# Graph attention chain on one core: GpSimd makes half of the packed score rows, VectorE reads packed q in five parts

## The chip, the cores and the metric

The kernel runs on one core of one Trainium2 chip. The metric is device microseconds of one execution; the median of three runs of the kernel before is 13883.3 us.

## What is computed

Eight graphs of 2048 nodes with 128 features go through four layers, each followed by `x = layernorm(x + layer(x))`. Layers 0, 2 and 3 are normalised graph convolutions (adjacency scaled by inverse square roots of its row sums on both sides, times x, times a 128x128 weight, plus a bias). Layer 1 is an attention without a product of queries and keys:

```
# layer 0:  out = (d * (adj + I) * d) @ x @ W.T + b
# layer 1
mask  = where(adj > 0, 0, -1e22)
q, k  = x @ WQ, x @ WK
h     = relu(q[:, None, :, :] + k[:, :, None, :])      # every pair of nodes, 128 channels
score = einsum("bijd,d->bij", h, p)
x     = layernorm(x + softmax(score + mask) @ x)
# layers 2 and 3: as layer 0, with |adj + I| and with no added I
```

The rectified sum over 128 channels for each of 8 x 2048 x 2048 pairs of nodes is nearly all of the work.

## The kernel before, in words

Channels lie on the 128 partitions, the 2048 nodes j on the free axis. For one node i one instruction makes a row, 128x2048: relu(q + k_i). TensorE then sums a row over its partitions with signs of p as weights, and writes into the four banks of `score`. A block is 128 nodes i, so a graph (a batch) has 16 blocks and the kernel 128. A block is made in 32 groups (places g = 0 to 31); a group has four rows, which TensorE takes together, 32 output partitions for each.

There are two sorts of rows. An "A" row is made by ScalarE in float32 from `q_of` (L861). A packed row holds for each node two half-precision words in one 32-bit word, is made with one maximum over `pairs_of` (L1110), and takes TensorE two passes of half-precision matmuls (L1269, `unit_window`), where an A row takes one of float32 (`sign_window`). The list `KIND` gives 12 of the 32 groups to ScalarE (2, 5, 7, 10, 13, 15, 18, 21, 23, 26, 29, 31) and 20 to VectorE. Each sort has a ring of two groups: a maker waits on `rows_used` until TensorE is through with the group two before, TensorE waits on `rows_ready`. GpSimd makes one packed row of nearly every block (`row`, group 1, beside VectorE's `masked_scores`) and one more in blocks with a step (`sum_row`, group 30, beside `sum_layer`). In blocks with units VectorE makes one or two packed rows of ScalarE's groups 18 and 7 (`lent_rows`, L1090).

Around the rows of block n every engine has side work at written-out places:
- of the block before: `masked_scores` (L1048: adds the mask to the four banks and takes the maximum), the exponential on ScalarE (L833), transposes and products on TensorE (L1154, L1242), and `norm_inputs`, `att_root` (GpSimd), `att_out` for the residual layer norm;
- units: in the first nine blocks of seven of the eight batches the adjacency of a later batch is transposed half a row tile at a time, with copies and sums on ScalarE (L769, L779, L782);
- steps: one 512-node step of layer 2 (blocks 2 to 5), 3 (blocks 6 to 9) or 0 (blocks 10 to 13): 16 tiles of pieces on TensorE (L1183), `scale_nodes`, `add_bias`, `sum_layer`, `norm_layer` on VectorE, `layer_root` on GpSimd.

So of the 128 blocks 42 hold units and a step, 42 a step alone, 21 units alone and 23 neither. Ahead of them an opening turns the first adjacency and runs layer 0 of the first batch; behind them a closing runs layers 2 and 3 of the last one. The order on each engine is the order of the program; SP issues all DMAs in one order of its own.

## Time and profile before

| | us |
|---|---|
| median of three runs (13880.59 to 13886.01) | 13883.3 |
| span of the profiled execution | 13883.0 |
| busy: TensorE / VectorE / ScalarE / GpSimd | 12956.7 / 13327.1 / 12942.7 / 1095.3 |
| opening, 128 blocks, closing | 188.3, 13515.4, 179.3 |

The program launches once, so the profiled span is the run but for 0.3 us. Three engines are busy for 93% to 96% of it, so the share alone does not say which one sets the pace; that is read by block. TensorE's granted clock is 0.989 on the mean.

### The profile page before, as it was taken

What the parts mean: (1) busy time and instruction counts of PE and PEld (TensorE: products, weight loads), DVE (VectorE), ACT (ScalarE), POOL (GpSimd) and SP (SyncE); (2) the same over time, 40 slices, a digit from 0 to 9 for tenths busy, and PEclk for the clock granted to TensorE, in tenths of its full rate; (3) what the DMA queues carried; (4) which work ended last, traced back from release to release, by engine and by line L of the source; (5) the groups of instructions that cost most, each with busy time, mean ns of one, the idle gap of its engine ahead of it and who ended that gap; (6) DMA issues with size and microseconds to landing.
All of it is one profiled execution on the core that took longest, in us unless ns stands there. A gap on an engine that the chain in (4) does not pass through costs nothing.

```text
span 13883.0 us, 318102 instructions
## 1 busy us (share of the span) xinstructions
PE 12956.7 (93%) x143877; PEld 5442.7 (39%) x143877; DVE 13327.1 (96%) x14041; ACT 12942.7 (93%) x8528; POOL 1095.3 (8%) x706
## 2 busy tenths in 40 slices
PE   7889989999899999999999998999989999899988
PEld 3333434443344333444334443344434444333333
DVE  7999999999999999999999999999999999999995
ACT  6999999999999999999999999999999999999994
POOL 0000000010000100010000100001100010000000
PEclk9999999999999999999999999999999999999999
DMA  4111112221122112221122211222112221011103
GB/s 144 52 46 49 50 58 84 89 63 44 61 90 90 59 37 74 86 87 56 44 72 86 84 59 37 77 87 84 59 36 82 84 80 58 32 49 52 43 12 111
DMA packets 680284, 918.70 MB, mean 66 GB/s; under 512 B 60432, under 2 KB 421904, under 8 KB 659472
## 3 DMA queue, kind: packets, MB, share of 16 engines
q1 hardware_dynamic: 678928, 898.35, 20.7%
q8 instruction: 1129, 18.50, 0.6%
q14 instruction: 227, 1.86, 0.0%
HBM read 705.23 MB, written 184.55 MB: 64 GB/s over the span
## 4 chain that ended last, share of the span: by engine, by line
DVE 56%; PE 34%; ACT 7%; issue 2%; DMA 1%; POOL 0%; SPq 0%; DVEq 0%; POOLq 0%; ACTq 0%
DVE big L1110 50%; PE score L1269 24%; ACT big L861 6%; PE acc L1183 5%; PE acc L1242 2%; PE turn L1154 2%; DVE att L1048 2%; DVE big L1090 1%; DVE gx L997 1%; DMA piece<-adj_turned 0%; DVE gx L976 0%; PE turn L1213 0%; DVE stats L984 0%; ACT q_pair L769 0%; DVE att L1037 0%
## 5 line engine op out<-in xcount | busy, mean ns | idle before, releaser
L1110 DVE TENSOR_SCALAR big<-q_pair,k_pair_cols 128x2048 f32<-128x2048 f32 x10029 | 12094.2, 1278 | 289.8 <-PE score L1269 272.4
L861 ACT ACTIVATE big<-q_f,k_cols 128x2048 f32<-128x2048 f32 x6060 | 11633.5, 1998 | 256.9 <-PE score L1269 247.5
L1269 PE MATMUL score<-big,unit_window 128*32 128x512 f16 x82592 | 5439.0, 394 | 750.3 <-DVE big L1110 716.7
L1269 PE MATMUL score<-big,sign_window 128*32 128x512 f32 x48480 | 5591.5, 595 | 69.2 <-ACT big L861 67.5
L1269 PEld LDWEIGHTS score<-big,unit_window 128*32 128x32 bf16 x82592 | 2308.1, 96 | 3952.0 <-DVE big L1110 1128.8
L1269 PEld LDWEIGHTS score<-big,sign_window 128*32 128x32 f32 x48480 | 1572.3, 110 | 3299.2 <-issue 2948.4
L1183 PE MATMUL acc<-piece,q_f 128*128 128x512 f32 x2944 | 1411.5, 602 | 18.1 <-DVE q_f L959 10.7
L668 POOL TENSOR_SCALAR att_var<-att_mom 128x1 f32<-128x1 f32 x128 | 73.4, 573 | 9809.0 <-DVE att_mom L1066 9809.0
L1183 PEld LDWEIGHTS acc<-piece,q_f 128*128 128x128 f32 x2944 | 503.1, 190 | 529.8 <-issue 470.2
L1242 PE MATMUL acc<-x,att_turned 128*128 128x128 f32 x4096 | 559.4, 280 | 0.0
L1242 PEld LDWEIGHTS acc<-x,att_turned 128*128 128x128 f32 x4096 | 504.1, 194 | 56.8 <-issue 56.8
L837 ACT ACTIVATE att_turned<-turn 128x512 f32<-128x512 f32 x512 | 299.6, 585 | 160.1 <-PE turn L1154 160.0
L769 ACT ACTIVATE q_pair<-turn 128x512 f32<-128x512 f32 x448 | 261.4, 584 | 146.7 <-PE turn L1154 146.6
L679 POOL TENSOR_SCALAR big<-q_pair,k_pair_cols 128x2048 f32<-128x2048 f32 x127 | 250.5, 1973 | 1436.5 <-DVE bank_max L1048 1436.5
L1154 PEld LDWEIGHTS turn<-ident,att 128*128 128x128 f32 x2048 | 220.3, 143 | 340.8 <-issue 335.8
L1154 PE MATMUL turn<-ident,att 128*128 128x128 f32 x2048 | 343.6, 291 | 3.8 <-ACT att L833 3.1
L1048 DVE CUSTOM_DVE_ANT_0 att<-score,att 128x512 f32<-128x512 f32 x512 | 323.1, 684 | 10.4 <-PE score L1269 10.3
L1154 PE MATMUL turn<-ident,q_pair 128*128 128x128 f32 x1920 | 296.7, 279 | 27.3 <-DMA q_pair<-in_adj_dram 20.3
L833 ACT ACTIVATE att<-att,neg_max 128x2048 f32<-128x2048 f32 x128 | 256.1, 2000 | 51.5 <-DVE neg_max L1052 51.5
L1154 PEld LDWEIGHTS turn<-ident,q_pair 128*128 128x128 f32 x1920 | 219.6, 142 | 122.8 <-issue 92.9
L691 POOL TENSOR_SCALAR big<-q_pair,k_pair_cols 128x2048 f32<-128x2048 f32 x84 | 165.6, 1971 | 1110.2 <-DVE gx L976 1110.2
L782 ACT ACTIVATE y_turned<-q_pair 128x1024 bf16<-128x1024 f32 x224 | 237.1, 1059 | 7.1
(95 smaller groups left out, 2876.3 us busy)
## 6 DMA issues: line engine op xcount, KB each, us to landing
piece<-adj_turned SPq DMA_DIRECT2D x1472, 256.0 KB, 2.7
att<-in_adj_dram SPq DMA_DIRECT2D x128, 1024.0 KB, 5.2
q_pair<-in_adj_dram SPq DMA_DIRECT2D x240, 512.0 KB, 4.5
adj_turned<-q_pair SPq DMA_DIRECT2D x224, 512.0 KB, 4.8
adj_turned<-big SPq DMA_DIRECT2D x16, 1024.0 KB, 13.5
q_f<-in_adj_dram SPq DMA_DIRECT2D x16, 512.0 KB, 5.4
gx<-in_x_dram SPq DMA_DIRECT2D x32, 256.0 KB, 4.0
q_kept<-q_pair SPq DMA_DIRECT2D x32, 256.0 KB, 3.7
```

What stands on the lines that cost most here:

```text
L679: pool.tensor_scalar(ring["D"][:, RANK[g] % RING * 4 + u, :], pairs_of(c + 1), 3.0e38, k_pair_cols[:, t % 2, QUAD * u + g:QUAD * u + g + 1 ...
L769: nc.scalar.activation(stage(c)[:, k * BANK:(k + 1) * BANK], turn[1][:], ACT.Copy).then_inc(turn_free[1], 1)
L782: nc.scalar.activation(unread, raw(c), ACT.Abs, accum_out=abs_part[:, u % 2, u // 2:u // 2 + 1]).then_inc(raw_abs_summed, 1)
L833: nc.scalar.activation(att[:], att[:], ACT.Exp, bias=neg_max[:], accum_out=row_sum[:]).then_inc(exp_ready, 1)
L837: nc.scalar.activation(att_turned[:, cc % 2, :], turn[0][:], ACT.Copy).then_inc(turn_free[0], 1)
L861: ins = nc.scalar.activation(ring["A"][:, RANK[g] % RING * 4 + u, :], q_of(c + 1), ACT.Relu, bias=k_cols[:, t % 2, QUAD * u + g:QUAD * u + ...
L1048: nc.vector.tensor_tensor_reduce(out=part, in0=score[:, cc, :], in1=part, scale=1.0, scalar=-3.0e38, op0=ALU.add, op1=ALU.max, accum_out=b ...
L1110: ins = nc.vector.tensor_scalar(ring["D"][:, RANK[g] % RING * 4 + u, :], pairs_of(c + 1), k_pair_cols[:, t % 2, QUAD * u + g:QUAD * u + g ...
L1154: ins = nc.tensor.transpose(turn[k][:, j * P:(j + 1) * P], src(j), ident[:])
L1183: nc.tensor.matmul(acc[1][:], scaled(c)[:, i, :], turned, start=(i == 0), stop=(i == T - 1)) \
L1242: ins = nc.tensor.matmul(acc[0][:, 0:D], att_turned[:, cc % 2, j * P:(j + 1) * P], x1[:, cc * PER + j, :], start=(cc == 0 and j == 0), sto ...
L1269: ins = nc.tensor.matmul(score[QUAD * u:QUAD * (u + 1), cc, :], (unit_window if pair else sign_window)[:, QUAD - 1 - g:2 * QUAD - 1 - g], ...
```

## The change

Packed rows are now made by VectorE and GpSimd together: in a packed group two rows each ("DDPP"), in two to four groups of a block one and three ("DPPP", `THIRD_ROWS`); the rows lent out of ScalarE's groups are GpSimd's. In blocks with units group 5 goes from ScalarE to the packed sort (`LEFT_OUT`). `THIN` asks for units in block 9, which has none, and so changes nothing. Counted over the program: VectorE 4864 rows (10113 before), GpSimd 5712 (211), ScalarE 5808 (6060).

Packed q lies in SBUF as five parts of 410 words at a pitch of 412, and is read as a 5x410 pattern by both engines, while a row is written as one run of 2050 words. The mask is loaded and read in the same five parts (two DMAs in place of one).

`scale_nodes`, `add_bias` and `degrees` go from VectorE to GpSimd (`diag_sizes` to ScalarE). The sums of a step stay in PSUM (`acc[0]`) until `norm_layer` has read them, so `project` and `weigh` wait for `layer_output` in place of `layer_summed`; the attention sum stays in `turn[0]`, so the first `turn_weights` of a block waits for `att_output`.

```diff
-        big = sb("big", [P, 8 * RING, N])
-        ring = {"D": big[:, 0:4 * RING, :], "A": big[:, 4 * RING:8 * RING, :]}
+        ring = {"D": sb("pair_rows", [P, 4 * RING, N + 2]), "A": sb("scalar_rows", [P, 4 * RING, N + 2])}
-        pair_bufs = [sb(f"q_pair_{i}", [P, N]) for i in range(2)]
+        pair_bufs = [sb(f"q_pair_{i}", [P, PARTS * PITCH]) for i in range(2)]
+        def in_parts(wide):
+            return wide[:].rearrange("p (c n) -> p c n", n=PITCH)[:, :, 0:PART]
         def pairs_of(b):
-            return pair_bufs[b % 2][:]
+            return in_parts(pair_bufs[b % 2])
+        att_sum = turn[0][:, 0:D]
+        THIRD_ROWS = {(True, True): (1, 25, 30), (True, False): (1, 25), (False, True): (1, 9, 25, 30), (False, False): (1, 25)}
+        LENT_ROWS = [(18, 3), (7, 3)]
+        def kinds(c, t):
+            return ["A" if g in SCALAR_GROUPS and (g != LEFT_OUT or not units_in(c, t)) else "D" for g in range(GROUPS)]
+        def makers(c, t, g):
+            if kinds(c, t)[g] == "A":
+                lent = LENT_ROWS[:1 if step_in(c, t) else 2] if units_in(c, t) else []
+                return "".join("P" if (g, u) in lent else "A" for u in range(P // QUAD))
+            if units_in(c, t) and t == SPARE_AT and g in THIN:
+                return "DDDP"
+            return "DPPP" if g in THIRD_ROWS[units_in(c, t), step_in(c, t)] else "DDPP"
...
+            def load_parts(wide, src, loaded):
+                whole = (PARTS - 1) * PART
+                sp.dma_start(in_parts(wide)[:, 0:PARTS - 1, :], src[:, 0:whole].rearrange("p (c n) -> p c n", n=PART)) \
+                    .then_inc(loaded, 16)
+                last = (PARTS - 1) * PITCH
+                sp.dma_start(wide[:, last:last + N - whole], src[:, whole:N]).then_inc(loaded, 16)
...
+            def rows_of(c, t, g):
                 n = block_of(c, t)
+                mine = [u for u in range(P // QUAD) if MAKERS[n, g][u] == "P"]
+                if mine:
...
+                    pool.wait_ge(rows_used[KINDS[n, g]], GROUP_NO[n, g] + 1)
+                    for u in mine:
+                        ins = pool.tensor_scalar(slot_row(n, g, u), pairs_of(c + 1), 3.0e38,
+                                                 k_pair_cols[:, t % 2, QUAD * u + g:QUAD * u + g + 1], ALU.min, ALU.max)
+                    ins.then_inc(rows_ready["P"], 1)
...
             def attention(c):
...
+                    side(c, place)
+                    rows_of(c, t, g)
+                    if g == ATT_ROOT_AT and (t > 0 or not one_of(c, FIRST)):
                         att_root(c * T + (T + t - 1))
...
             def sum_layer(c, name, s):
...
-                    ins = nc.vector.scalar_tensor_tensor(out=gx[:, t, :], in0=acc[0][:, j * P:(j + 1) * P],
-                                                         scalar=dis[name][:, t:t + 1], in1=gx[:, t, :],
+                    part = acc[0][:, j * P:(j + 1) * P]
+                    ins = nc.vector.scalar_tensor_tensor(out=part, in0=part, scalar=dis[name][:, t:t + 1], in1=gx[:, t, :],
                                                          op0=ALU.mult, op1=ALU.add)
...
             def mask(n):
-                dve.wait_ge(mask_loaded, n * 16 + 16)
-                nc.vector.tensor_scalar(att[:], att[:], 0.0, NEG_INF, ALU.is_le, ALU.mult).then_inc(mask_ready, 1)
+                dve.wait_ge(mask_loaded, n * 32 + 32)
+                nc.vector.tensor_scalar(att_wide[:, 0:N + 2], in_parts(att_wide), 0.0, NEG_INF, ALU.is_le, ALU.mult).then_inc(mask_ready, 1)
...
+                        dve.wait_ge(rows_used[KINDS[n, g]], GROUP_NO[n, g] + 1)
+                        for u in mine:
+                            ins = nc.vector.tensor_scalar(slot_row(n, g, u), pairs_of(c + 1),
                                                           k_pair_cols[:, t % 2, QUAD * u + g:QUAD * u + g + 1],
                                                           None, ALU.max)
                         ins.then_inc(rows_ready["D"], 1)
+                    if before and g == MASKED_AT[0]:
+                        masked_scores(n)
...
             def project(c, name, s):
...
-                    pe.wait_ge(layer_summed, n)
+                    pe.wait_ge(layer_output, n)
...
             def turn_weights(m, cc):
                 pe.wait_ge(turn_free[0], weight_use(m, cc) + AHEAD)
+                if cc == 0:
+                    pe.wait_ge(att_output, m + AHEAD)
...
             def score_rows(c, t, g):
...
+                n = block_of(c, t)
+                kind, who = KINDS[n, g], MAKERS[n, g]
+                for e in "ADP":
+                    if e in who:
+                        pe.wait_ge(rows_ready[e], made(e, n, g))
```

## Rows read from the trace of the kernel before

**Rows 1.** The profile's page, part 1: busy time, share, instructions of each engine.
```profile
PE 12956.7 (93%) x143877; PEld 5442.7 (39%) x143877; DVE 13327.1 (96%) x14041; ACT 12942.7 (93%) x8528; POOL 1095.3 (8%) x706
```
**Rows 2.** Busy time by stretch: opening, the 128 blocks, closing.
```profile
core 0: us, PE busy (x) PEld busy (x) DVE busy (x) ACT busy (x) POOL busy (x), PEclk, DMA share, GB/s
0.00:188.30 188.30, 118.73 (x485) 69.29 (x485) 87.25 (x178) 72.67 (x126) 14.93 (x18) 0.88 0.67 229
188.30:13703.70 13515.40, 12693.53 (x142992) 5311.66 (x142992) 13200.16 (x13715) 12860.72 (x8389) 1069.38 (x670) 0.99 0.20 62
13703.70:13883.00 179.30, 144.40 (x400) 61.79 (x400) 39.69 (x150) 9.26 (x14) 10.95 (x18) 0.95 0.64 200
```
**Rows 3.** Same view, one block each: units alone, neither, step alone, both.
```profile
3664.43:3768.77 104.34, 93.54 (x1085) 38.40 (x1078) 104.20 (x102) 101.82 (x72) 5.42 (x4) 0.98 0.26 79
5160.42:5261.04 100.62, 87.30 (x1084) 34.76 (x1080) 100.44 (x98) 97.35 (x57) 5.42 (x4) 1.00 0.12 42
4734.92:4841.75 106.83, 103.61 (x1134) 44.20 (x1128) 103.61 (x113) 98.47 (x59) 9.94 (x8) 1.00 0.19 60
4306.52:4413.62 107.10, 103.81 (x1142) 44.84 (x1140) 103.62 (x112) 105.05 (x75) 8.39 (x7) 1.00 0.32 96
```
**Rows 4.** Waits over the 128 blocks: who waited for whom, us in total, times, longest.
```profile
PE score L1269 <- DVE big L1110: 716.7, 577, 2.8
PE score L1269 <- ACT big L861: 67.5, 76, 2.0
DVE big L1110 <- PE score L1269: 272.4, 305, 2.7
```
**Rows 5.** Groups of instructions over the span: busy us, mean ns; idle before.
```profile
L1110 DVE TENSOR_SCALAR big<-q_pair,k_pair_cols 128x2048 f32<-128x2048 f32 x10029 | 12094.2, 1278 | 289.8 <-PE score L1269 272.4 <-DMA q_pair<-q_pair_kept 11.4
L861 ACT ACTIVATE big<-q_f,k_cols 128x2048 f32<-128x2048 f32 x6060 | 11633.5, 1998 | 256.9 <-PE score L1269 247.5 <-DMA q_f<-q_kept 8.9
L1037 DVE TENSOR_SCALAR att<-att 128x2048 f32<-128x2048 f32 x128 | 155.9, 1218 | 0.0
L966 DVE TENSOR_TENSOR gx<-gx,bias_layer 128x512 f32<-128x512 f32 x96 | 65.5, 682 | 0.1
L918 DVE TENSOR_REDUCE deg_part<-q_f 128x1 f32<-128x1024 f32 x16 | 19.4, 1212 | 2.1 <-DMA q_f<-in_adj_dram 2.0
```
**Rows 6.** VectorE's groups in the block with both: rows, and the bias.
```profile
L1110 DVE TENSOR_SCALAR big<-q_pair,k_pair_cols 128x2048 f32<-128x2048 f32 x79 | 95.5, 1277 | 3.3 <-PE score L1269 3.2
L1090 DVE TENSOR_SCALAR big<-q_pair,k_pair_cols 128x2048 f32<-128x2048 f32 x1 | 1.3, 1280 | 0.0
```
**Rows 7.** GpSimd's instructions over the span: duration ns, least / median / most.
```profile
L679 POOL TENSOR_SCALAR big<-q_pair,k_pair_cols x127: 1968/1971/2000, 294.3 to 13604.2; 128x2048 f32<-128x2048 f32 x127
L670 POOL TENSOR_TENSOR att_rstd<-att_var,minus_half x128: 567/2234/2277, 377.5 to 13715.5; 128x1 f32<-128x1 f32 x128
L664 POOL TENSOR_TENSOR rstd<-var_eps,minus_half x96: 1030/2258/2437, 106.4 to 13878.0; 128x4 f32<-128x4 f32 x96
L662 POOL TENSOR_SCALAR var_eps<-moments x96: 228/1270/1275, 106.1 to 13877.7; 128x4 f32<-128x4 f32 x96
```
**Rows 8.** Timeline at 6956.5 to 6963 us: GpSimd's row, VectorE beside it.
```profile
6958.63 1.98 POOL L679 TENSOR_SCALAR big<-q_pair,k_pair_cols 128x2048 f32<-128x2048 f32 x1 [17.68 <-DVE bank_max L1048]
6959.04 0.69 DVE L1048 CUSTOM_DVE_ANT_0 att<-score,att 128x512 f32<-128x512 f32 x1
6960.46 3.67 DVE L1110 TENSOR_SCALAR big<-q_pair,k_pair_cols 128x2048 f32<-128x2048 f32 x3
```
**Rows 9.** Timeline of TensorE in the block with both: float32 and packed groups.
```profile
4387.14 3.80 PE L1269 MATMUL score<-big,unit_window 128*32 128x512 f16 x64
4390.76 3.62 PE L1269 MATMUL score<-big,sign_window 128*32 128x512 f32 x32
4394.19 2.00 PE L1269 MATMUL score<-big,unit_window 128*32 128x512 f16 x32
```
**Rows 10.** Timeline of the closing: scaling, pieces, root and norm of one step.
```profile
13720.89 0.69 DVE L959 TENSOR_TENSOR q_f<-gx,dis_use 128x512 f32<-128x512 f32 x1 [4.48 <-DMA gx<-x_kept]
13745.19 10.91 PE L1183 MATMUL acc<-piece,q_f 128*128 128x512 f32 x22
13749.40 1.11 DVE L997 TENSOR_SCALAR gx<-gx,moments,rstd 128x128 f32<-128x128 f32 x4 [1.49 <-POOL rstd L664]
```
**Rows 11.** The page, part 6: DMA issues of the mask, us to landing.
```profile
att<-in_adj_dram SPq DMA_DIRECT2D x128, 1024.0 KB, 5.2
```

382 lines of the change are left out of this document (163 added, 219 removed).

## The prediction

> **What bounds the kernel now.** I read the busy shares first: VectorE 96%, TensorE and ScalarE 93% each, GpSimd 8% [rows 1]. Three engines so close cannot be told apart by a share over the whole span, so next comes the view by stretch: 13515 of the 13883 us lie in the 128 blocks, 105.6 us each [rows 2]. Then one block of each of the four types [rows 3]; the reader is to see which engine's busy time comes nearest to the block's length. With neither units nor a step it is VectorE, 100.4 of 100.6 us, with TensorE at 87.3. With units alone it is VectorE again, 104.2 of 104.3. With a step alone VectorE and TensorE tie at 103.6 of 106.8. With both, ScalarE leads at 105.1, TensorE and VectorE are within 1.5 us of it, and the block takes 107.1. The waits say the same from the other side: TensorE waits 717 us for VectorE's packed rows and only 68 for ScalarE's, and VectorE waits 272 us back [rows 4]. So VectorE is the bound, by 3 us over ScalarE and 13 over TensorE where nothing else is going on, and by nothing at all in the 84 blocks with a step, where TensorE stands right behind it. That is where most of an offload is lost: 84 of 128 blocks cannot go below TensorE's 102 to 104 us.
>
> These four blocks times their counts (21, 23, 42, 42) make 13,489 us, 0.2% under the 13,515 of the stretch, so they stand for it.
>
> **The price of a packed row.** VectorE: 12094.2 us / 10029 = 1.206 us from row to row, 1.278 us each by itself [rows 5]. A row has 2048 words, so this is 0.59 ns per word. The trace's other forms on VectorE go slower: from 512 elements (0.682 us, L966) to 1024 (1.212 us, L918) it is 1.035 ns per element [rows 5]. If the five-part pattern takes VectorE from two words a step to one, a row gains 1026 steps: 1.206 + 1026 x 1.035 ns = 2.27 us; from L918 alone, less the 0.07 us by which rows overlap, 2.20. I take 2.25. The other end is 1.21, no slowing at all.
>
> GpSimd: 1.97 us a row, least 1.968 and most 2.000 in 127 [rows 7]. These ran one at a time beside VectorE's L1048, which stayed at 0.69 us, and VectorE's next row appears only as GpSimd's ends [rows 8]. How rows follow each other there is not shown. Below, 1.97; above, I allow 2.3 (a gap of 0.1 to 0.3 us, or a price for the five parts). I take 1.97, the row's own.
>
> Why slow VectorE down? GpSimd's small operations show it: the same root of one element takes 0.57 us at least and 2.23 at the median, the same small addition 0.23 and 1.27 [rows 7]; the differences, 1.66 and 1.04 us, are one VectorE row and a part, the work that runs beside them. While VectorE makes rows at two words a step, GpSimd is held out. The Trainium skill, "SBUF — State Buffer", section "Who interferes with whom", says that the two engines share a port pair, that it is locked for a whole instruction, and that VectorE takes it only in its two-port modes or with two SBUF inputs; "VectorE: DVE Perf Modes", section "What auto-detection actually checks", wants the outermost counts of source and destination both even or equal. Here they are 5 and 2050, so by that rule VectorE goes at one element a step and lets GpSimd run; L1048, one SBUF input, agrees [rows 8]. No row of the trace has the five-part form itself.
>
> **The change, block by block.** VectorE now makes 80 rows a block less one or two of GpSimd's, plus lent ones: 81 (units), 79 (neither), 78 (step), 79 (both). In the block shown with both, 79 and a lent one stand, the edges of the stretch included [rows 6]. Taking the rows at 1.206 from VectorE's busy time [rows 3] leaves 6.5, 5.1, 9.5 and 8.3 us of other work. Out of that go the scalings (four at 0.68 in the units block shown) and the bias (0.68 [rows 5]) in blocks with a step. In comes the mask at one word a step, 1.22 to 2.25, and about 0.3 in step blocks for norms that read PSUM. After, with 40, 38, 36 and 39 rows at 2.25: units 90 + 4.9 = 94.9; neither 85.5 + 6.2 = 91.7; step 81 + 10.2 = 91.2; both 87.8 + 9.0 = 96.8.
>
> GpSimd makes 46, 42, 44 and 46 rows at 1.97: 90.6, 82.7, 86.7, 90.6. To that come the roots at their least, 0.8 us for the attention and 1.3 for a step [rows 7], and about two 128x512 operations of two inputs per step (scaling, bias). Nothing in the trace shows those on GpSimd; a quarter of a row is 0.5 us, a whole row 1.97, VectorE's own 0.68. I take 1.2. After: units 91.4, neither 83.5, step 91.4, both 95.3.
>
> ScalarE loses group 5 in blocks with units: four rows at 11633.5 / 6060 = 1.92 us [rows 5], 7.7 us. After: 94.1, 97.4, 98.5, 97.4.
>
> TensorE's rows stay but for group 5, which goes from a float32 group (3.62 us) to a packed one (3.80 / 2 = 1.90) [rows 9], 1.7 us less. After: 91.8, 87.3, 103.6, 102.1. The lent rows take what they took.
>
> The longest of each type: units 94.9 (VectorE), neither 97.4 (ScalarE), step 103.6 (TensorE), both 102.1 (TensorE). A block is longer than its busiest engine; now by 0.1, 0.2, 3.2 and 2.0 us [rows 3], least where one engine leads alone. After the change TensorE leads its second by 5 us in step blocks, but each packed group needs two makers, and the ring is still two groups deep. I add 1.5 us everywhere (ends 0 and 3.2). Blocks: 96.4, 98.9, 105.1, 103.6, that is 7.9 x 21 + 1.7 x 23 + 1.7 x 42 + 3.5 x 42 = 425 us less.
>
> **What is moved past queues.** GpSimd's queue now holds rows behind everything else it does. `scale_nodes` waits for loads and for `layer_output`, `layer_root` for VectorE's moments, `att_root` for its attention statistics; behind each stand GpSimd's rows, and TensorE waits for those. VectorE is at the same place in the program within the two groups of the ring, and waited for the same loads before without a row of note [rows 4]; so nothing, with a stall of one row (2 us) per step at the worst, which the 3.2 covers. `project` and `weigh` now wait for the norm, not the sum: the norm comes at place 40, the next `weigh` at place 42, `project` at 60; VectorE runs ahead of TensorE, so nothing. `att_out` comes one place later, before its reader by six groups. SP issues two DMAs for the mask; it lands in 5.2 us [rows 11] and has five groups, some 16 us.
>
> Opening and closing: the first scaling of three layers lies on the path (0.69 each [rows 10]; 1.2 on GpSimd, +1.6 us in all), the degrees are small operations in a row (+1). In the closing the norm ends by 13750.5 while the pieces run until 13756.1 [rows 10], so the new wait of `project` is hidden. I take +5 (0 to 15).
>
> Sum: 13883.0 - 425 + 5 = 13,463; the span is the run but for 0.3 us. Prediction 13,460 us, 3.0% less. With the margin at 0 or 3.2 us the same sum gives 13,270 to 13,680, its own range.
>
> **Rivals.**
>
> GpSimd becomes the bound (slower side). Point: a row that costs more than 2.12 us makes 46 rows + 4.7 exceed TensorE's 102.1 in blocks with both. At 2.2 us the blocks are 103.5, 98.9, 105.1 and 107.4, a gain of 118, so 13,770. From 2.24 the kernel is slower; at 2.3 the blocks are 108.1, 98.9, 107.4 and 112.0: 14,160. For it: 4 us is all the slack, and no two rows in a row were ever seen there. Against it: 127 rows within 32 ns [rows 7]. Chance 0.19: 0.11 between 2.12 and 2.24, 0.08 above.
>
> The two engines still shut each other out (slower; the change does not do what it says): the parts leave VectorE at two words a step, or GpSimd is held out at one as well. With rows of both in sequence, at 1.206 and 1.97, the blocks would be 144, 134, 139 and 146 us: 39.4 x 21 + 33 x 23 + 32.2 x 42 + 38.5 x 42 = 4,560 more, 18,440. The small operations [rows 7] show that the exclusion is real; [rows 8] speaks against it at one word a step. Chance 0.05.
>
> Nothing gained: pairing costs 3.3 us a block more than my 1.5, as when one of two makers is always late. Then 13,880. For it: the ties that now cost up to 3.2 [rows 3]. Chance 0.06, half of it within 0.2%.
>
> More gained: the busy times hide waiting, since packed groups take 2.00 us when TensorE comes from something else and 1.90 in a run [rows 9]. Twenty groups at 0.1 are 2 us less for TensorE in 84 blocks, 170 us: 13,290, and below that with no margin. Chance 0.10.
>
> **How the numbers follow.** Forecast 0.60, more gained 0.10, GpSimd a little late 0.11: faster by over 0.2% (28 us, what a measurement can tell here) 0.60 + 0.10 + 0.11 + 0.02 = 0.83; within 0.2% 0.04; slower 0.13 (GpSimd 0.08, exclusion 0.05). The range 13,260 to 13,800 leaves out the slower cases and the tail of "more".
>
> **What would show it.** In the changed profile: VectorE's rows near 2.3 us each and some 4864 of them, GpSimd's near 1.97 and busy for about 11,900 us, its root of one element back at 0.57. TensorE idle for under 3 us in step blocks, and leading there; ScalarE leading in blocks with neither. I am wrong if GpSimd's rows stand above 2.1, if TensorE waits mostly for GpSimd, or if VectorE's rows stay at 1.28 us.

## The result and the profile after

The changed kernel takes 13927.2 us (median of six runs, 13922.0 to 13932.6) against 13882.6 us of the kernel before (six runs): 1.0032 times as long, interval 1.0021 to 1.0044. I had forecast 13,460 us, 467 us less than that.

The prices that the forecast rests on came out. First the page of the changed kernel, part 1 (against [rows 1]) and its costliest groups, part 5 (against [rows 5] and [rows 7]); the columns are busy us, mean ns of one, then idle time before.

```profile
PE 12944.8 (93%) x143877; PEld 6304.3 (45%) x143877; DVE 12353.1 (89%) x8531; ACT 12465.2 (90%) x8292; POOL 11710.4 (84%) x6447
...
L688 POOL TENSOR_SCALAR pair_rows<-q_pair,k_pair_cols 128x2050 f32<-128x2050 f32 x5628 | 11036.4, 1980 | 1855.6 <-PE score L1247 1827.5
L1088 DVE TENSOR_SCALAR pair_rows<-q_pair,k_pair_cols 128x2050 f32<-128x2050 f32 x4864 | 11076.7, 2341 | 1287.0 <-PE score L1247 1272.6
L908 ACT ACTIVATE scalar_rows<-q_f,k_cols 128x2048 f32<-128x2048 f32 x5808 | 11159.1, 2004 | 231.9 <-PE score L1247 222.0
L1247 PE MATMUL score<-pair_rows,unit_window 128*32 128x512 f16 x83936 | 5467.1, 396 | 713.7 <-DVE pair_rows L1088 560.6
...
L1029 DVE TENSOR_SCALAR att<-att 128x2050 f32<-128x2050 f32 x128 | 291.7, 2279 | 0.0
```

VectorE's row takes 2.341 us, 11076.7 / 4864 = 2.28 from row to row (2.25 forecast). GpSimd's takes 1.980 us, 11036.4 / 5628 = 1.96 from row to row (1.97 forecast). No engine is at 96% any more; VectorE fell from 13327 busy us to 12353 [rows 1], and yet the kernel is longer. So the time is in waits. The same block of each type as in [rows 3], by stretch: units alone, neither, step alone, both. Columns: window, its length, busy time of PE, PEld, DVE, ACT, POOL, granted clock, DMA.

```profile
3679.99:3786.69 106.70, 93.31 (x1097) 44.26 (x1087) 97.14 (x55) 97.25 (x70) 93.84 (x52) 0.98 0.27 79
5195.15:5294.57 99.42, 89.99 (x1076) 40.67 (x1072) 96.12 (x55) 95.79 (x56) 83.26 (x45) 0.97 0.13 43
4778.22:4883.34 105.12, 104.26 (x1129) 52.66 (x1128) 92.62 (x69) 98.32 (x60) 89.53 (x51) 1.00 0.20 61
4342.01:4451.71 109.70, 104.39 (x1141) 51.32 (x1140) 98.14 (x71) 96.77 (x71) 93.28 (x52) 0.98 0.31 94
```

The two types without units gained (100.62 to 99.42, 106.83 to 105.12); the two with units lost (104.34 to 106.70, 107.10 to 109.70). In the units block no engine is busy for more than 97.25 of 106.70 us, in the block with both TensorE stands still for 5.3. Single blocks scatter, so here are the mean lengths over all blocks of a type, taken from the end of one block's row maximum to the next (us; the first block, one with units alone, has no mark ahead of it, so 20 of the 21 are left; the columns of e1, e9, e12 and e8 belong to the experiments):

| type (blocks) | before | forecast | after | e1 | e9 | e12 | e8 |
|---|---|---|---|---|---|---|---|
| units (20) | 104.1 | 96.4 | 104.4 | 102.6 | 99.0 | 99.0 | 89.7 |
| neither (23) | 101.2 | 98.9 | 98.6 | 98.8 | 99.1 | 98.5 | 86.1 |
| step (42) | 106.8 | 105.1 | 105.7 | 105.7 | 105.7 | 104.6 | 102.4 |
| both (42) | 107.4 | 103.6 | 110.7 | 105.8 | 106.2 | 106.2 | 104.5 |

Against the forecast the blocks with both lost 7.1 x 42 = 298 us and those with units 8.0 x 20 = 160; the others make 0.6 x 42 - 0.3 x 23 = 18. Blocks with units, alone or with a step, hold nearly all of the miss.

Who waits for whom, over the span of the changed kernel (us in total, times, longest), against [rows 4]:

```profile
POOL pair_rows L688 <- PE score L1247: 1827.5, 1012, 6.2
DVE pair_rows L1088 <- PE score L1247: 1272.6, 756, 6.4
ACT q_pair L808 <- PE turn L1134: 765.5, 150, 13.7
PE score L1247 <- DVE pair_rows L1088: 560.6, 342, 4.5
PE score L1247 <- POOL pair_rows L688: 132.4, 96, 7.4
```

TensorE waits for VectorE's rows, hardly for GpSimd's; but VectorE waits more than twice as long for TensorE. An engine with time to spare that is late nevertheless is late at certain places. The timeline of TensorE in a block with both shows them: groups 2 to 9, then VectorE's rows of the same stretch, then ScalarE's copy of the units (start, us, what, and in brackets the idle time before).

```profile
4237.13 3.65 PE L1247 MATMUL score<-scalar_rows,sign_window 128*32 128x512 f32 x32
4240.56 2.07 PE L1247 MATMUL score<-pair_rows,unit_window 128*32 128x512 f16 x32
...
4243.62 2.03 PE L1247 MATMUL score<-pair_rows,unit_window 128*32 128x512 f16 x32
4248.04 2.02 PE L1247 MATMUL score<-pair_rows,unit_window 128*32 128x512 f16 x32 [2.39 <-DVE pair_rows L1088]
...
4252.55 2.07 PE L1247 MATMUL score<-pair_rows,unit_window 128*32 128x512 f16 x32 [1.47 <-DVE pair_rows L1088]
4254.39 3.67 PE L1247 MATMUL score<-scalar_rows,sign_window 128*32 128x512 f32 x32
4258.34 2.09 PE L1247 MATMUL score<-pair_rows,unit_window 128*32 128x512 f16 x32 [0.27 <-DVE pair_rows L1088]
4262.85 3.24 PE L1247 MATMUL score<-pair_rows,unit_window 128*32 128x512 f16 x32 [2.42 <-DVE pair_rows L1088]
```
```profile
4234.36 18.14 DVE L1088 TENSOR_SCALAR pair_rows<-q_pair,k_pair_cols 128x2050 f32<-128x2050 f32 x8 [3.55 <-PE score L1247]
```
```profile
4251.12 0.60 ACT L808 ACTIVATE q_pair<-turn 128x512 f32<-128x512 f32 x1 [7.11 <-PE turn L1134]
```

After ScalarE's group 2 (4237.13) come the packed groups 3, 4, 5 and 6 without one of ScalarE's between them. VectorE makes eight rows in 18.14 us: two rows a group, 4.5 us for each group. TensorE takes 2.0 us for a packed group. VectorE could begin the eight only when TensorE had freed a place of the ring, after 3.55 us of waiting; at its pace groups 3 and 4 were done by about 4238.9 and 4243.4, just in time. Groups 5 and 6 begin 4.42 and 4.51 us after the one ahead, at VectorE's pace, with 2.39 and 1.47 us of idle time (the rest is TensorE's own work). Groups 8 and 9 are still late by 0.27 and 2.42. This block is typical: over the 42 blocks with both, TensorE's idle time ahead of groups 5, 6, 8 and 9 is 2.39, 1.17, 0.25 and 2.36 us in the mean, and next to nothing elsewhere. Meanwhile ScalarE, which lost group 5, waits 7.11 us for a transpose that TensorE issues behind the late groups.

### The profile page after: what moved, and what is told of

The parts are those of the page before. It is cut to its first block, busy times and chain, and to the rows that moved or that the text cites. A ratio compares the mean times of both kernels' runs of the same rounds, so it can differ in the third digit from the quotient of the medians.

```text
span 13920.2 us, 320252 instructions
## 1 busy us (share of the span) xinstructions
PE 12944.8 (93%) x143877; PEld 6304.3 (45%) x143877; DVE 12353.1 (89%) x8531; ACT 12465.2 (90%) x8292; POOL 11710.4 (84%) x6447
## 4 chain that ended last, share of the span: by engine, by line
PE 57%; ACT 18%; DVE 17%; POOL 6%; issue 2%; DMA 1%; SPq 0%; POOLq 0%; DVEq 0%; ACTq 0%
PE score L1247 42%; ACT scalar_rows L908 16%; DVE pair_rows L1088 15%; PE acc L1163 8%; POOL pair_rows L688 5%; PE turn L1134 3%; PE acc L1224 2%; PE acc L1181 1%; DVE q_pair L1016 0%; DMA piece<-adj_turned 0%; DVE gx L997 0%; PE acc L1169 0%; ACT q_pair L808 0%; PE turn L1193 0%; ACT att_turned L884 0%
## 5 line engine op out<-in xcount | busy, mean ns | idle before, releaser
L688 POOL TENSOR_SCALAR pair_rows<-q_pair,k_pair_cols 128x2050 f32<-128x2050 f32 x5628 | 11036.4, 1980 | 1855.6 <-PE score L1247 1827.5
L1088 DVE TENSOR_SCALAR pair_rows<-q_pair,k_pair_cols 128x2050 f32<-128x2050 f32 x4864 | 11076.7, 2341 | 1287.0 <-PE score L1247 1272.6
L908 ACT ACTIVATE scalar_rows<-q_f,k_cols 128x2048 f32<-128x2048 f32 x5808 | 11159.1, 2004 | 231.9 <-PE score L1247 222.0
L1247 PE MATMUL score<-pair_rows,unit_window 128*32 128x512 f16 x83936 | 5467.1, 396 | 713.7 <-DVE pair_rows L1088 560.6
L1247 PE MATMUL score<-scalar_rows,sign_window 128*32 128x512 f32 x46464 | 5424.5, 596 | 153.4 <-ACT scalar_rows L908 152.1
L1247 PEld LDWEIGHTS score<-pair_rows,unit_window 128*32 128x32 bf16 x83936 | 2873.8, 97 | 3452.7 <-issue 1043.0
L1247 PEld LDWEIGHTS score<-scalar_rows,sign_window 128*32 128x32 f32 x46464 | 1810.9, 110 | 2981.2 <-issue 2602.2
L808 ACT ACTIVATE q_pair<-turn 128x512 f32<-128x512 f32 x448 | 262.1, 585 | 765.5 <-PE turn L1134 765.5
L1029 DVE TENSOR_SCALAR att<-att 128x2050 f32<-128x2050 f32 x128 | 291.7, 2279 | 0.0
L880 ACT ACTIVATE att<-att,row_parts 128x2048 f32<-128x2048 f32 x128 | 256.4, 2003 | 12.9 <-DVE row_parts L1044 12.9
L821 ACT ACTIVATE y_turned<-q_pair 128x1024 bf16<-128x1024 f32 x224 | 237.0, 1058 | 7.1
L818 ACT ACTIVATE y_turned<-q_pair 128x1024 bf16<-128x1024 f32 x224 | 235.1, 1049 | 0.0
## 6 DMA issues: line engine op xcount, KB each, us to landing
adj_turned<-pair_rows SPq DMA_DIRECT2D x8, 1024.0 KB, 11.3
```

Source lines behind the costliest of these rows:

```text
L688: ins = pool.tensor_scalar(slot_row(n, g, u), pairs_of(c + 1), 3.0e38, k_pair_cols[:, t % 2, QUAD * u + g:QUAD * u + g + 1], ALU.min, ALU.max)
L808: nc.scalar.activation(stage(c)[:, k * BANK:(k + 1) * BANK], turn[1][:], ACT.Copy).then_inc(turn_free[1], 1)
L880: nc.scalar.activation(att, att, ACT.Exp, bias=neg_max, accum_out=row_sum).then_inc(exp_ready, 1)
L908: ins = nc.scalar.activation(slot_row(n, g, u)[:, 0:N], q_of(c + 1), ACT.Relu, bias=k_cols[:, t % 2, QUAD * u + g:QUAD * u + g + 1])
L1029: nc.vector.tensor_scalar(att_wide[:, 0:N + 2], in_parts(att_wide), 0.0, NEG_INF, ALU.is_le, ALU.mult).then_inc(mask_ready, 1)
L1088: ins = nc.vector.tensor_scalar(slot_row(n, g, u), pairs_of(c + 1), k_pair_cols[:, t % 2, QUAD * u + g:QUAD * u + g + 1], None, ALU.max)
```

## Experiments

The expectations name their theories by letters. A, from this timeline: leaving out group 5 (`LEFT_OUT = 5`) made groups 3 to 6 a run of four packed groups, TensorE falls behind there, and ScalarE, whose copies wait for TensorE, comes out late. D is its later and sharper form, first written down for e9: a run may not be longer than the ring, since only as many groups as the ring holds can be made ahead; each further one costs TensorE VectorE's 4.5 us less its own work. The rivals: one of the two makers is late wherever the groups lie (B), any group taken from ScalarE costs (C), TensorE's own work is the floor, the two engines still shut each other out, or the chain of the degrees in block 9.

**e1: group 5 stays with ScalarE.**

```diff
-            return ["A" if g in SCALAR_GROUPS and (g != LEFT_OUT or not units_in(c, t)) else "D" for g in range(GROUPS)]
+            return ["A" if g in SCALAR_GROUPS else "D" for g in range(GROUPS)]
```

> Group 5 stays with ScalarE in blocks with units, all else as changed. Theory A (leaving group 5 out makes groups 3, 4, 5, 6 four packed groups in a row, each 4.6 us of VectorE; TensorE falls behind, ScalarE's unit copies wait for it in order, and ScalarE is late for the rest of the block): with the twelve float32 groups evenly spaced again the waits of ScalarE for unit transposes fall from 766 us to under 300, blocks with both go from 110.7 to 106-107 us (ScalarE's 105 busy us), units alone from 104.4 to 102-103, and the whole is 13,550 to 13,700 us. Theory B (each packed group needs two makers, and GpSimd's queue holds lent rows and scalings in blocks with units, so that one of the two is late wherever the groups lie): blocks with both stay at 109 us or more, 13,880 or more in all.

Measured: 13683.3 us, 0.9856 of before [0.984, 0.9872]; 244 us under the changed kernel, and now faster than before. This is what theory A expected and B did not. Blocks with both fall by 4.8 us, those with units by 1.8; the others hardly move. Waits of e1 over the span, and a block with both by stretch:

```profile
PE score L1247 <- DVE pair_rows L1088: 231.0, 171, 4.5
...
ACT q_pair L808 <- PE turn L1134: 51.0, 56, 1.9
```
```profile
4258.67:4363.83 105.16, 104.20 (x1141) 50.46 (x1140) 93.59 (x68) 104.20 (x75) 89.38 (x50) 1.00 0.32 98
```

TensorE's wait for VectorE goes from 560.6 to 231.0 us, and ScalarE's for the transposes from 765.5 to 51.0. ScalarE does the work of one group more, 104.20 us in all, and the block is 4.5 us shorter: taking work from ScalarE was not what this block needed. But e1 also changes how many packed groups there are; e10 keeps the counts and changes the order alone.

**e2: eleven of ScalarE's groups in blocks with units, spaced anew, with the copies moved.**

```diff
+    ELEVEN = [2, 5, 8, 11, 14, 17, 20, 22, 25, 28, 31]
-        COPY_IN = {10: 0, 13: 1, 18: 2, 23: 3}
+        COPY_TWELVE = {10: 0, 13: 1, 18: 2, 23: 3}
+        COPY_ELEVEN = {8: 0, 11: 1, 17: 2, 22: 3}
...
-        LENT_ROWS = [(18, 3), (7, 3)]
+        LENT_ROWS = [(17, 3), (8, 3)]
```

> ScalarE keeps eleven groups in blocks with units, as changed, but at 2, 5, 8, 11, 14, 17, 20, 22, 25, 28, 31, so that no more than two packed groups stand in a row; the copies of weights, the lent rows and one group of one and three move to neighbours that fit. Theory A: ScalarE's load falls to 97 us and no run of four is left, so TensorE's 102 to 104 us set blocks with both: 103.5 to 105.5, and the whole is 13,400 to 13,520 us, below the run that keeps group 5. Theory B: no better than 13,850, since the number of rows of each maker is the same as in the changed kernel.

Measured: 14051.3 us, 1.0124 [1.0109, 1.0139]. A miss: no run is longer than two, and it is 124 us slower than the changed kernel. The timeline of TensorE in a block with both says that I had made other chains late:

```profile
4412.26 3.65 PE L1250 MATMUL score<-scalar_rows,sign_window 128*32 128x512 f32 x32 [1.49 <-ACT scalar_rows L911]
...
4424.71 1.50 PE L1250 MATMUL score<-scalar_rows,sign_window 128*32 128x512 f32 x12 [1.36 <-ACT scalar_rows L911]
...
4478.56 3.05 PE L1250 MATMUL score<-pair_rows,unit_window 128*32 128x512 f16 x32 [3.04 <-DVE pair_rows L1091]
```

Group 8 and group 11 are ScalarE's, and ScalarE's copies now stood among their rows only two groups and one group behind TensorE's transposes (four and three in the changed kernel), so ScalarE waited for TensorE and then TensorE for ScalarE. That is 4.0 of the 7.5 us that TensorE idles in a block with both. The other 3.5 are waits for VectorE, 3.1 of them at group 27 (the last line), the second of a run of two: the full ring had stopped VectorE for 4.46 us, since TensorE had 5.0 us of other work ahead of group 23, and then VectorE had groups 26 and 27 to make while TensorE took 24, 25 and 26 one after another. So a run as long as the ring can be late as well. Theory B, "no better than 13,850", came true here as far as the number goes; it falls with e9, which has the same rows for each engine.

**e3: group 21 is left out in place of 5.**

```diff
-    LEFT_OUT = 5
+    LEFT_OUT = 21
```

> Group 21 is left out instead of 5, so the run of four packed groups is 19 to 22; number of rows as changed. Theory A, if any run of four costs: TensorE falls behind there and ScalarE waits in the copies at places 22 and 27, blocks with both stay at 109 to 111 us, 13,850 to 13,980 in all. If it is the place (groups 3 to 6 lie right behind the masked scores, which take VectorE 3 us, and ScalarE's exponential and sums lie there too): blocks with both at 105 to 107, 13,500 to 13,700. Theory B: no change, 13,927.

Measured: 13866.8 us (ten runs), 0.9989 [0.998, 0.9998]: 60 us under the changed kernel, 183 above e1. The run of four is now 19 to 22, and the idle time of TensorE has moved with it, to groups 21 and 22:

```profile
4384.19 3.26 PE L1247 MATMUL score<-pair_rows,unit_window 128*32 128x512 f16 x32 [2.81 <-DVE pair_rows L1088]
4388.70 2.05 PE L1247 MATMUL score<-pair_rows,unit_window 128*32 128x512 f16 x32 [1.26 <-DVE pair_rows L1088]
```

That is the third and the fourth of the run, and the sums are close: 2.39 + 1.47 = 3.86 us there, 2.81 + 1.26 = 4.07 here. Blocks with both stay long, 110.2 us in place of 110.7; those with units alone fall from 104.4 to 102.4. Theory A holds where both lie in a block, and there it matters little which group is left out as long as a run of four results.

**e4: one part in place of five**, so that VectorE reads packed q in one run.

```diff
-    PARTS = 5
+    PARTS = 1
...
-                whole = (PARTS - 1) * PART
...
+                for h in range(2):
+                    sp.dma_start(wide[:, h * HALF:(h + 1) * HALF], src[:, h * HALF:(h + 1) * HALF]).then_inc(loaded, 16)
```

> Packed q and the mask lie in one part of 2050 words instead of five of 410, read as one run; rows and places as changed. If the five parts are what lets the two engines run together: VectorE's rows fall back to 1.28 us each, GpSimd's rows wait for them or the other way round, a packed group costs 2 x 1.2 + 2 x 1.97 us in series, and the whole is near 18,400 us (at least 16,000). If GpSimd's rows and VectorE's at two words a step run together after all: VectorE at 60 us busy a block, 13,600 to 13,900 us.

Measured: 17120.6 us (one run). Its groups:

```profile
L685 POOL TENSOR_SCALAR pair_rows<-q_pair,k_pair_cols 128x2050 f32<-128x2050 f32 x5628 | 15445.0, 2763 | 254.1 <-PE score L1244 227.8 <-DMA q_pair<-q_pair_kept 25.4
L1085 DVE TENSOR_SCALAR pair_rows<-q_pair,k_pair_cols 128x2050 f32<-128x2050 f32 x4864 | 12540.6, 2632 | 3019.4 <-PE score L1244 3004.7 <-DMA q_pair<-q_pair_kept 12.2
L1244 PE MATMUL score<-pair_rows,unit_window 128*32 128x512 f16 x83936 | 6010.6, 429 | 3145.9 <-POOL pair_rows L685 3107.5 <-DVE pair_rows L1085 20.3 <-issue 9.3
```

The exclusion is real, and the five parts lift it. With one part a row of VectorE takes 2.63 us in the mean, 1.26 at least and 2.99 at the median, though VectorE needs 1.28 for one in the kernel before [rows 5]: the other 1.35 us of the mean pass inside the instruction, and GpSimd's row grows from 1.98 to 2.76. In five parts all of VectorE's rows lie between 2.31 and 2.35. The Trainium skill, "VectorE: DVE Perf Modes", section "What auto-detection actually checks", has VectorE take the two-port mode only where the outermost counts of source and destination are both even or equal; five parts against one run are neither. VectorE's row, 1.26 us at least with one part and never under 2.31 with five, agrees.

**e5: eleven groups, the runs of three put late** (24 to 26 and 28 to 30), where TensorE has side work.

```diff
+    ELEVEN = [2, 5, 7, 10, 13, 15, 18, 20, 23, 27, 31]
-            return ["A" if g in SCALAR_GROUPS and (g != LEFT_OUT or not units_in(c, t)) else "D" for g in range(GROUPS)]
+            return ["A" if g in (ELEVEN if units_in(c, t) else SCALAR_GROUPS) else "D" for g in range(GROUPS)]
```

> ScalarE keeps eleven groups in blocks with units: 2, 5, 7, 10, 13, 15, 18, 20, 23, 27, 31. The first half is spaced as with twelve, the copies of weights and the lent rows keep their places, and the long runs of packed groups (24 to 26, 28 to 30) lie where TensorE has four pieces and a unit beside them. Theory A (TensorE idles where a run of packed groups, 4.6 us each on VectorE, meets little other work of TensorE's): blocks with both at 105 to 107 us with under 2.5 us of TensorE's idle time, units alone at 99 to 101, 13,590 to 13,690 in all. Theory C (taking any group from ScalarE costs, since ScalarE then runs ahead into its in-order copies and comes out late): blocks with both at 109 or more, 13,850 or more.

Measured: 14094.6 us, 1.0154 [1.0137, 1.0171], slower than the changed kernel by 167 us. I had thought that the side work would cover the third group; it did not. TensorE in a block with both:

```profile
4474.27 2.77 PE L1248 MATMUL score<-pair_rows,unit_window 128*32 128x512 f16 x32 [2.84 <-DVE pair_rows L1089]
...
4493.56 3.61 PE L1248 MATMUL score<-pair_rows,unit_window 128*32 128x512 f16 x32 [4.29 <-POOL pair_rows L689]
```

These are groups 26 and 30, the third of each run; the first waits for VectorE, the second for GpSimd, the other maker, which has three rows of group 30 to make (`THIRD_ROWS`). Of the 8.0 us that TensorE idles in a block with both, in the mean, 4.3 are this wait for GpSimd and 2.9 that at group 26. My expectation failed, and theory C's, 13,850 or more, came true as a number; e9 refutes it, since ScalarE makes eleven groups there too. Theory D fits, sharper than I had used it until then: already the third group is late.

**e6 and e7: the thinner group of GpSimd in the block of the degrees**, on e1 and on e5. In the changed kernel the rule "DDDP" asks for units in the block where t is `SPARE_AT`, and there are none; here it gets a condition that can be met.

```diff
-            if units_in(c, t) and t == SPARE_AT and g in THIN:
+            if t == SPARE_AT and not one_of(c, LAST) and g in THIN:
```

> Group 5 with ScalarE, and the rule that gives five groups of block 9 as DDDP made to hold (it asked for units in block 9, which has none, so it never did). In block 9 GpSimd makes the degrees and three roots of 2.9 us, and the block takes 113.4 us in seven batches where its neighbours take 104 to 106. If that chain on GpSimd is why: block 9 at 106 to 108, 13,630 to 13,660 in all, 25 to 50 us under the run that only keeps group 5. If something else makes block 9 long (the layer's scaling, which also lies there): 13,680 and block 9 still over 112.

> The eleven groups and the rule for block 9 together. If the two causes are separate their gains add: 35 to 50 us below the run with the eleven groups alone, 13,550 to 13,650 in all.

Measured: e6 13676.6 us, 0.9851 [0.9836, 0.9866], beside e1's 0.9856; e7 14098.9, 1.0157 [1.0142, 1.0172], beside e5's 1.0154. The intervals overlap: no difference of the whole is shown. e7 misses its range by 450 us. e6 comes out beside its second case, which blames something other than GpSimd's chain; but it does not clear that chain. Block 9 falls from 113 to 111.8 us: with three rows of VectorE in group 9, TensorE waits 4.75 us there for VectorE in place of 7.07 for GpSimd. e11 comes back to it.

**e8: short rows.** On e1; all three makers write only the first 410 of a row's columns (whole rows stay where a slot is first used and in the lent rows), so that rows are never late and TensorE does all of its work. The other 1638 columns are left out of what the makers compute.

```diff
+        def full_row(n, g, u):
+            return GROUP_NO[n, g] < RING or (KINDS[n, g] == "A" and MAKERS[n, g][u] == "P")
...
-                            ins = nc.vector.tensor_scalar(slot_row(n, g, u), pairs_of(c + 1),
+                            full = full_row(n, g, u)
+                            ins = nc.vector.tensor_scalar(slot_row(n, g, u) if full else slot_row(n, g, u)[:, 0:PART],
+                                                          pairs_of(c + 1) if full else pairs_of(c + 1)[:, 0, :],
```

> Group 5 with ScalarE, and all three makers write only the first 410 columns of a row (the first use of each ring slot and the lent rows are whole), so rows are never late and the scores are not the reference's; TensorE's instructions are those of the run that keeps group 5. If TensorE's busy time is its own work: blocks with both at 104 to 105 us, step alone 102 to 103, 13,000 to 13,200 in all, and so no split of the rows can bring blocks with both under 104. If its busy time hides waiting, as my 102.1 us and the rival of more gain had it: blocks with both at 100 to 102, 12,700 to 12,950 in all.

Measured: 12931.1 us (one run). By stretch: both, units, neither, step.

```profile
3966.44:4070.48 104.04, 104.04 (x1142) 55.58 (x1141) 30.98 (x68) 43.06 (x78) 36.75 (x49) 1.00 0.34 99
3351.22:3442.73 91.51, 91.51 (x1104) 53.81 (x1097) 29.64 (x53) 41.85 (x76) 39.60 (x50) 1.00 0.31 93
4775.54:4860.67 85.13, 85.13 (x1066) 49.77 (x1062) 28.22 (x56) 33.90 (x60) 32.64 (x44) 1.00 0.15 51
4377.99:4482.22 104.23, 104.23 (x1130) 54.42 (x1129) 31.45 (x70) 33.86 (x59) 36.12 (x50) 1.00 0.20 61
```

The whole falls into the range that I gave for hidden waiting, but the blocks with a step are where I expected them if TensorE's busy time is its own work. TensorE has no idle time left, so the last column of the table is its floor with twelve of ScalarE's groups. In blocks with both it is 104.5 us, where TensorE's busy time in e1 is 104.8: the busy times hide hardly any waiting there. In the other two types e1's are 3 to 4 us longer, 92.7 against 89.7 with units alone and 90.0 against 86.1 with neither; a lower clock is part of that (0.985 and 0.974 in e1, 1.00 in e8). e1 lies 1.3 us above it in blocks with both and 3.3 in those with a step; the 13 us that e1 still has above it in the other two types are the makers'.

**e9: twenty-one packed groups, no run longer than two, and transposes, copies, products and mask moved with the groups** in blocks with units.

```diff
+    ELEVEN = [2, 5, 8, 11, 14, 17, 20, 23, 26, 29, 31]
...
+        TURN_TWELVE, TURN_ELEVEN = {6: 0, 10: 1, 14: 2, 18: 3}, {6: 0, 11: 1, 15: 2, 20: 3}
+        COPY_TWELVE, COPY_ELEVEN = {10: 0, 13: 1, 18: 2, 23: 3}, {11: 0, 14: 1, 20: 2, 23: 3}
+        MULTIPLY_TWELVE, MULTIPLY_ELEVEN = {10: 0, 14: 1, 18: 2, 23: 3}, {11: 0, 15: 1, 20: 2, 24: 3}
...
-        LENT_ROWS = [(18, 3), (7, 3)]
+        LENT_ROWS = [(17, 3), (8, 3)]
...
-                    if g == MASK_LOAD_AT:
+                    if g == (21 if units_in(c, t) else MASK_LOAD_AT):
```

> Eleven float32 groups in blocks with units, at 2, 5, 8, 11, 14, 17, 20, 23, 26, 29, 31: no run of packed groups longer than two, and transposes, copies and products of the weights moved so that each copy lies at least three groups behind its transposes. Theory D (the ring holds two packed groups, so of a run only the first two can be made ahead, however much time there was before; each further one costs TensorE VectorE's 4.6 us less its own 1.9): TensorE's idle time in blocks with both falls from 6.2 us to under 2, these blocks take 103.5 to 105.5, units alone 98 to 100, and the whole is 13,480 to 13,600 us, under the run that keeps group 5. Theory C (taking any group from ScalarE costs): 13,850 or more.

Measured: 13633.9 us, 0.982 [0.9805, 0.9835], a little above the range expected; so are the blocks with both (106.2 us), while TensorE's idle time in them, 1.5 us, is as low as expected. The makers have exactly as many rows as in the changed kernel, and it is 293 us faster: 5.4 us in each block with units, 4.5 in each with both. A block with both by stretch, and TensorE at groups 6 and 7:

```profile
4219.81:4325.81 106.00, 104.32 (x1141) 49.16 (x1140) 97.94 (x71) 97.76 (x71) 93.37 (x52) 1.00 0.33 97
```
```profile
4239.10 2.01 PE L1249 MATMUL score<-pair_rows,unit_window 128*32 128x512 f16 x32
4241.57 2.02 PE L1249 MATMUL score<-pair_rows,unit_window 128*32 128x512 f16 x32 [0.46 <-DVE pair_rows L1090]
```

VectorE's and ScalarE's busy times are those of the changed kernel within 1 us (98.14 and 96.77 there); the longest idle time ahead of a group in this block is 0.5 us in place of 2.4. e9 moves more than the groups, though, and e2, with equal rows and no run longer than two either, is 417 us slower: what else of the places is needed was not told apart.

**e10: e1 with the run of four put back**, at equal rows for each engine: twelve groups, 8 in place of 5.

```diff
+    MOVED = [2, 7, 8, 10, 13, 15, 18, 21, 23, 26, 29, 31]
-            return ["A" if g in SCALAR_GROUPS and (g != LEFT_OUT or not units_in(c, t)) else "D" for g in range(GROUPS)]
+            return ["A" if g in (MOVED if units_in(c, t) else SCALAR_GROUPS) else "D" for g in range(GROUPS)]
```

> Twelve float32 groups as in the run that keeps group 5, but in blocks with units group 8 in place of group 5, so that 3 to 6 are four packed groups in a row; every engine has the same rows as there. Theory D: TensorE idles at groups 5, 6 and 9 again, 5 to 7 us in blocks with both, which take 109 to 111, and the whole is 13,860 to 13,980 us. If the number of rows and not their order sets it (theories B and C): 13,660 to 13,710, as with group 5 kept.

Measured: 13962.3 us, 1.0056 [1.0041, 1.0071]: 279 us more than e1, though no engine got more rows to make. Blocks with both take 111.1 us. TensorE at groups 5 and 6:

```profile
4379.93 2.03 PE L1248 MATMUL score<-pair_rows,unit_window 128*32 128x512 f16 x32 [2.40 <-DVE pair_rows L1089]
...
4384.44 2.04 PE L1248 MATMUL score<-pair_rows,unit_window 128*32 128x512 f16 x32 [1.46 <-DVE pair_rows L1089]
```

In this block the idle times are those of the changed kernel to 0.01 us. So the order of the groups costs by itself, at equal rows; and e9 shows that ScalarE's smaller load does not. Not all of the 279 us is VectorE's lateness in the run: of 4.7 us of TensorE's idle time in a block with both, in the mean, 2.8 are for VectorE and 1.9 for ScalarE at group 13, in an order where ScalarE's groups 7 and 8 stand side by side. TensorE's busy time is 1.5 longer too, at a lower clock (last section).

**e11: e1, and in the block of the degrees (block 9) two edits**: group 9 gets two rows of GpSimd in place of three, and ScalarE makes the sizes six places earlier.

```diff
-            if units_in(c, t) and t == SPARE_AT and g in THIN:
-                return "DDDP"
+            if t == SPARE_AT and g == 9 and not one_of(c, LAST):
+                return "DDPP"
...
-                if place == DEGREE_AT and not one_of(c, LAST, CLOSING):
+                if place == DEGREE_AT - 6 and not one_of(c, LAST, CLOSING):
```

> Group 5 with ScalarE; in block 9 of the batches with degrees group 9 is DDPP instead of DPPP, and ScalarE makes the sizes of the diagonal six places earlier (GpSimd's degrees wait 4.4 us for them, then 7.1 us of TensorE's idle time follow at group 9). If these two make block 9 long: 113.4 us to 105-108, 13,630 to 13,660 in all; if not, 13,680.

Measured: 13630.4 us, 0.9817 [0.9803, 0.9832], 53 us under e1. In e1, six batches have a block 9 of 113 us, and GpSimd is why; its timeline there, and TensorE's row of group 9:

```profile
4489.87 0.22 POOL L697 TENSOR_TENSOR deg_part<-deg_part 128x16 f32<-128x16 f32 x1 [4.41 <-ACT diag_fix L828]
...
4491.41 3.92 POOL L688 TENSOR_SCALAR pair_rows<-q_pair,k_pair_cols 128x2050 f32<-128x2050 f32 x2
...
4495.64 2.92 POOL L738 TENSOR_TENSOR dis_new<-deg_sum,minus_half 128x16 f32<-128x16 f32 x1 [0.15 <-POOL dis_hold L732]
4498.55 9.77 POOL L688 TENSOR_SCALAR pair_rows<-q_pair,k_pair_cols 128x2050 f32<-128x2050 f32 x5
```
```profile
4504.57 3.60 PE L1247 MATMUL score<-pair_rows,unit_window 128*32 128x512 f16 x32 [7.07 <-POOL pair_rows L688]
```

The same block by stretch, in e1 and then in e11:

```profile
4469.54:4582.97 113.43, 104.75 (x1115) 49.64 (x1114) 91.53 (x68) 98.37 (x60) 100.47 (x62) 0.95 0.20 59
```
```profile
4456.52:4562.53 106.01, 103.50 (x1115) 49.92 (x1114) 93.71 (x68) 98.35 (x58) 98.57 (x61) 0.98 0.21 63
```

GpSimd's wait of 4.41 us for ScalarE, and a root of 2.92, stood ahead of its rows for group 9. Those six blocks (not seven, as e6 has it) fall to between 104.6 and 106.2 us, 7.7 each in the mean. The seventh block with degrees lies in the first batch and has no step. Its group 9 was "DDPP" already, so there only the earlier sizes act, and it falls as much; in e1 and then in e11:

```profile
1118.24:1226.27 108.03, 95.49 (x1080) 45.71 (x1076) 92.46 (x53) 100.29 (x60) 94.74 (x57) 0.95 0.13 39
```
```profile
1116.16:1216.58 100.42, 91.59 (x1080) 42.13 (x1076) 92.36 (x54) 100.21 (x58) 94.75 (x57) 1.00 0.13 42
```

So in that block the earlier sizes are enough: GpSimd's wait for them, 8.38 us in e1, is gone. What the second edit adds in the other six was not told apart.

**e12: e9 and the two edits of e11 together.** To the lines of e9 come these:

```diff
+            if t == SPARE_AT and g == 9 and not one_of(c, LAST):
+                return "DDPP"
...
+                if place == DEGREE_AT - 6 and not one_of(c, LAST, CLOSING):
```

> Runs of at most two and the mended block 9 together. By theory D the two gains add: 13,440 to 13,570 us, the best of all runs.

Measured: 13577.0 us, 0.9778 [0.9762, 0.9794], the fastest of all: 2.2% less than before, 350 us less than the changed kernel, and 7 above the range expected. The two gains add up: e9's 293 us under the changed kernel, and 57 more by the two edits, which gave 53 on e1.

## Why the prediction was wrong

**Right.** The prices: 2.28 and 1.96 us a row against 2.25 and 1.97; the mask at one word a step, 2.28 us (L1029), just above my upper end of 2.25. In the block with both, the busy times forecast were 96.8, 95.3 and 97.4 for VectorE, GpSimd and ScalarE; the trace has 98.14, 93.28 and 96.77. The rivals "GpSimd becomes the bound" (1.98 us in the mean, 44 of 5712 rows above 2.1, the longest 2.46; TensorE waits 132 us for it) and "the two engines still shut each other out" are refuted, the second with its price: without the five parts it is 17,120 us, not 18,440. The packed rows of both end to end would be 5628 x 1.98 + 4864 x 1.28 = 17,370, more than the whole run, so even there some of them overlap; I had put all of them and VectorE's other work into the sequence. "More gained" has little for it in e8: in the 84 blocks with a step TensorE's busy time falls by 0.3 to 0.6 us from e1, not by 2. Blocks with a step came out at 104.5 for 105.1 without the six of block 9, (4440.7 - 6 x 113.3) / 36. Blocks with neither came out at 98.6 for 98.9, partly by luck: ScalarE's 97.4 is 95.9 in the mean, and the margin 2.7 in place of 1.5. None of my three signs of being wrong appeared, and yet the kernel is slower: none of them looked at where in a block a row is late. Two slips in the sums change nothing: the four blocks make 13,490.5 us, not 13,489, and GpSimd's other work, 0.8 + 1.3 + 2.4, is 4.5 and not 4.7.

**The step that failed**: "each packed group needs two makers, and the ring is still two groups deep. I add 1.5 us everywhere (ends 0 and 3.2)." I named the ring and gave it the margin that the old blocks had, one number for all types, and did not lay the groups out in their order. In blocks with both the measured margin is 6.2 us, TensorE's idle time; with units alone the block is 7.4 us longer than its busiest engine (104.4 against VectorE's 97.0).

Before, a group took VectorE alone 4 x 1.21 = 4.8 us, and TensorE a run of two 3.80 [rows 9]; now it takes 4.5 with both makers, no faster for a run that outgrows the ring. VectorE's load of 97 of 104 us was a mean; the same change that lowered it made a run of four, by leaving out group 5. TensorE's idle time in a block with both is 6.2 us in the mean (2.8 before, 1.0 in e1, 1.5 in e9), in one with units alone 13.7 (11.3, 9.8 and 7.9). Of the 467 us, 293 come back with e9, which changes the order and the places tied to it; from the other side e10 puts the run back into e1, at equal work, for +279.

The rest of the miss in these blocks is a term too small: with both, TensorE's busy time is 104.5 us for 102.1; with units alone, VectorE's is 97.0 for 94.9.

"Nothing gained", with 13,880 us the nearest to the time, had the right place (one of two makers is late) and the wrong form: not a tie in every block, but one run, in the 63 blocks with units, that can be moved.

**Smaller.** In block 9 I had the degrees as small operations of the opening alone; their wait and root stand ahead of GpSimd's rows in seven batches, 57 us (e12 against e9). The "stall of one row per step at the worst" that I allowed was there the wrong measure: GpSimd's wait was for ScalarE, 4.41 us, and TensorE stood for 7.07.

**Open.** e12 is still 117 us above the forecast. In blocks with both I had 102.1 us for TensorE; by its busy time it has 104.7 in e9 with group 5 packed and 104.8 in e1 with group 5 at float32, so the 1.7 us that I took off did not show. e8 has 104.5 with twelve of ScalarE's groups; no run had short rows with eleven, so whether e9's busy time holds waits too short to be seen as idle time, or TensorE's floor is no lower, is not settled. The traces point to the first: in the two blocks shown the times of TensorE's sorts of matmul, each by itself, fall by 2.3 us from e1 to e9 (float32 rows 43.8 to 40.3, packed rows 41.5 to 42.5, unit transposes 4.3 to 4.5, the others equal), while its busy time stays (104.20 and 104.32). A ring of three groups, the direct test of the depth, was not tried.

## What to carry to other kernels

When the makers of a pipeline are slower per item than the reader but keep up on the mean, write out the order of the items: a run longer than the ring costs the difference, less the reader's other work there, on every further item, whatever the busy shares say. Even a run as long as the ring is late (3.1 us at e2's group 27) where the ring stood full before it and the reader then has little else to do. Taking work from an engine by removing an item that stood between two runs joins them; move its neighbours, and the steps tied to their places, along with it. Price an offload by the busiest engine of each stretch, and then check each place where the order of makers changes.

## What the hardware showed

A wait of TensorE can cost more than itself. In the changed kernel the group at 4262.85 us took 3.24 us where its like take 2.02 to 2.09. The stretches before, of it, and of an earlier group behind nearly the same wait, by granted clock (the last but two of the columns):

```profile
4248.04:4250.00 1.96, 1.96 (x33) 0.83 (x33) 1.96 (x1) 0.00 (x0) 1.96 (x2) 1.00 0.00 0
...
4260.43:4262.85 2.42, 0.01 (x2) 0.01 (x2) 2.42 (x3) 1.54 (x4) 2.30 (x2) 1.00 0.00 0
4262.85:4266.00 3.15, 3.15 (x32) 1.05 (x32) 3.15 (x2) 0.00 (x0) 1.62 (x1) 0.57 0.00 0
```

After 2.42 us without work, the last of four waits in 17 us, the clock stood at 0.57 in the mean of the next 3.15 us, so mostly at its lower level of 1.2 GHz, and the group lost 1.2 us more; behind the wait of 2.39 us at 4248.04 it stayed at 1.00. The group behind e3's 2.81 us took 3.26 and that behind e1's 7.07 took 3.60. Over all blocks with both, e10 has a mean clock of 0.987 and TensorE busy for 106.3 us with the same matmuls for which e1, at 1.000, needs 104.8.
